# The steps of one-pass edge attention: written out instead of looped, in a four-layer graph network

### What is the reference?

```python
Q = (x @ Wq).reshape(n, H, D)      # n = 6250, H = 8, D = 32
K = (x @ Wk).reshape(n, H, D)
V = (x @ Wv).reshape(n, H, D)
scores = jnp.einsum('ehd,ehd->eh', Q[dst], K[src]) * SCALE
attn_max = jnp.zeros((n, H), scores.dtype).at[dst].max(scores)
w = jnp.exp(scores - attn_max[dst])
attn_sum = jnp.zeros((n, H), w.dtype).at[dst].add(w)
w = w / (attn_sum[dst] + 1e-08)
msg = V[src] * w[:, :, None]
out = jnp.zeros((n, H, D), msg.dtype).at[dst].add(msg)
```

### What was edited?

The loop of 16 rounds is gone: TensorE, ScalarE and DVE have all 54 steps written out one after the other. Semaphore targets and offsets that were computed from the loop's counter become constants. The steps themselves, their order on each engine and all data are the same. The loops of GpSimd and of SyncE stay.

```diff
-        STEP_LOOPS = (TURNS - 2) // 3
-
-        def steps_of(eng, step, st=None, per=0):
-
-            step((0, 0), True, False, False)
-            step((0, 1), True, True, False)
-            with eng.Fori(0, STEP_LOOPS) as i:
-                if st is not None:
-                    st.enter(i, per)
-                for c in range(3):
-                    step((i, 2 + c), True, True, True)
-                if st is not None:
-                    st.leave(STEP_LOOPS)
-            for n in range(2 + 3 * STEP_LOOPS, TURNS):
-                step((0, n), True, True, True)
-            step((0, TURNS), False, True, True)
-            step((0, TURNS + 1), False, False, True)
+        def steps_of(step):
+
+            for n in range(TURNS + 2):
+                step((0, n), n < TURNS, 1 <= n <= TURNS, n >= 2)
@@ attention_tensor
-            steps_of(pe, step)
+            steps_of(step)
@@ attention_scalar
-            steps_of(act, step)
+            steps_of(step)
@@ attention_vector
-        LINK_STEPS = 7
-            steps_of(v, step, st, 3 * LINK_STEPS)
+            steps_of(step)
```

### Where does the old version spend its time?

One profiled execution on the slowest core, in us unless ns is written; L12 is line 12 of the kernel. 1 busy time (PEld: TensorE's weight loads), 2 busy tenths in 40 slices (PEclk: granted clock), 3 DMA queues, 4 the chain that ended last, 5 costly groups with the idle time before them and its releaser, 6 DMA issues.

```text
span 8228.0 us, 152540 instructions
## 1 busy us (share of the span) xinstructions
PE 6233.3 (76%) x35779; PEld 4522.3 (55%) x35780; DVE 4617.2 (56%) x12390; ACT 2222.8 (27%) x5372; POOL 1847.4 (22%) x2226
## 2 busy tenths in 40 slices
PE   5466666799986899979999866666666746787776
PEld 4111111587976787858788654444444634454454
DVE  8899999512122212151111578888888565666666
ACT  0366666301000000020000144444442212333333
POOL 0100000000000000000000155555551006777740
PEclk5555555798988898979999989999998877666678
DMA  1244444454978684525554277777773004444431
GB/s 58 75 132 132 132 132 132 143 204 152 366 280 331 275 304 175 199 72 199 183 201 169 97 258 249 237 245 253 235 249 102 0 12 118 125 126 122 125 87 56
DMA packets 675551, 1387.64 MB, mean 169 GB/s; under 512 B 149278, under 2 KB 523086, under 8 KB 623819
## 3 DMA queue, kind: packets, MB, share of 16 engines
q1 hardware_dynamic: 565232, 1053.06, 36.6%
q0 software_dynamic: 107904, 330.32, 13.2%
q10 hardware_dynamic: 2178, 2.08, 0.1%
HBM read 1183.73 MB, written 202.18 MB: 168 GB/s over the span
## 4 chain that ended last, share of the span: by engine, by line
PE 43%; DVE 20%; issue 16%; DMA 8%; DVEq 6%; POOL 4%; ACT 3%; SPq 0%; ACTq 0%; POOLq 0%
PE bank L1049 24%; PE bank L2025 6%; PE bank L1150 4%; DMA ACC<-joins_d 4%; DVE arena L875 2%; DVE arena L902 2%; POOL X L1341 2%; DVE ACC L1599 1%; DMA X<-kv_table,arena 1%; PE bank L1131 1%; ACT arena L871 1%; DVE arena L648 1%; PE bank L856 1%; POOL arena L1341 1%; PE bank L1991 1%
## 5 line engine op out<-in xcount | busy, mean ns | idle before, releaser
L1049 PE MATMUL bank<-arena 128*128 128x384 bf16 (+2 forms) x9800 | 1342.4, 298 | 142.7 <-DVE arena L1021 113.7
L1096 DVE TENSOR_REDUCE node_max<-bank 128x128 f32<-128x384 f32 (+2 forms) x392 | 169.6, 433 | 2096.6 <-PE bank L1054 2096.6
L1049 PEld LDWEIGHTS bank<-arena 128*128 128x128 f16 x9800 | 1168.9, 145 | 300.4 <-DVE arena L1021 115.4
L1049 PE MATMUL bank<-arena,ACC 128*128 128x384 bf16 (+2 forms) x9800 | 1054.3, 269 | 105.2 <-DMA ACC<-joins_d 52.6
L856 PE MATMUL bank<-arena 128*128 128x392 f16 x1568 | 776.3, 505 | 387.5 <-DVE arena L875 240.4
L1049 PEld LDWEIGHTS bank<-arena,ACC 128*128 128x128 f16 x9800 | 957.3, 149 | 194.6 <-DVE arena L1021 44.6
L1174 ACT ACTIVATE arena<-bank 128x256 f32<-128x256 f32 (+3 forms) x600 | 202.3, 337 | 2638.4 <-PE bank L1131 2429.4
L1964 POOL DMA_INDIRECT arena<-xp_table,arena x832 | 830.7, 998 | 286.4 <-issue 256.5
L2025 PE MATMUL bank<-arena 128*128 128x258 f32 x1664 | 719.9, 576 | 203.3 <-DVE ACC L2172 138.4
L871 ACT CAST arena<-bank 128x392 f16<-128x392 f32 x1568 | 749.6, 486 | 458.3 <-DVE arena L902 215.3
L1167 POOL COPY arena<-ACC 128x256 f32 (+3 forms) x250 | 80.6, 324 | 3362.9 <-DVE ACC L1100 2772.2
(11 more groups left out here) (423 smaller groups left out, 9413.0 us busy)
## 6 DMA issues: line engine op xcount, KB each, us to landing
arena<-counts_d SPq DMA_DIRECT2D x200, 1568.0 KB, 6.1
ACC<-counts_d SPq DMA_DIRECT2D x200, 1568.0 KB, 6.9
counts_d<-arena SPq DMA_DIRECT2D x1568, 98.0 KB, 1.7
arena<-seqb_d SPq DMA_DIRECT2D x105, 512.0 KB, 5.9
dlast<-q_table SPq DMA_DIRECT2D x278, 128.0 KB
X<-q_table SPq DMA_DIRECT2D x278, 128.0 KB
norm_work<-q_table SPq DMA_DIRECT2D x138, 128.0 KB
ACC<-q_table SPq DMA_DIRECT2D x138, 128.0 KB
```

The lines of the kernel that those rows point to most:

```text
L1049: m = pe.matmul(got[:, 0:3 * w], weights[:, s, :], hsplit[:, s * 3 * w:(s + 1) * 3 * w], start=(s == 0), stop=(extra_rows and s == TILES - 1))
```

### How long did it take before?

| | |
|---|---|
| time before, median of 3 | 8222.84 us (8215.82 to 8224.61) |
| the profiled execution's own time | 8229.73 us |
| its span in the trace | 8228.0 us |
| mean granted TensorE clock | 0.802 |
| busy, whole span | PE 6233.3, DVE 4617.2, ACT 2222.8, POOL 1847.4 us |
| steps of the attention | about 4780 to 6269 us |
| stretch 6127 to 6153 us (26 us) | PE 18.75, DVE 24.13, ACT 12.50, POOL 15.73 us busy; DMA share 0.84 |
| stretch 5241 to 5326 us (85 us) | PE 57.40, DVE 72.43, ACT 37.86, POOL 48.12 us busy; DMA share 0.79 |

### Did it help?

Faster: a run takes 1.2% less time than it did.

The written-out kernel took 8118.5 us (median of 4 runs, 8115.6 to 8131.4) against 8223.7 us for the kernel before in the same comparison: 105 us less, a ratio of 0.9875 with a 95% interval of 0.9858 to 0.9892. The forecast was 8100 us, between 8070 and 8132.

A forecast was written before the change was run, and what follows sets the result against it. The prediction took DVE, closely followed by the gathers, to bound the attention's steps. Removing 15 seams (116 us), plus a small weight for the faster written-out pace, gave 8222.8 - 123 = 8100 us, between 8070 and 8132.

The forecast's parts named there:

- DVE's pause at the jump back of its loop: Attention, between two rounds: DVE's scaling of ACC idle with nothing to wait for, 15 times, about 6.2 us each, 92.8 us.
- Removing the pauses gains what they cost: Attention, between rounds: a seam costs 7.7 us, somewhat more than its idle time, and 15 of them 116 us.
- The pace of 24.92 us of the last written-out steps: Steps 50 and 51: at their pace a seam would be worth 10.8 us, the whole 162 us; given small weight.
- Part is given back to gathers: Attention's ring: without pauses DVE may wait more for gathers, already 29.8 us in 14 times for one half; no price.
- The rival, code coming in too slowly for 54 written-out steps: Attention: instruction fetch beside gathers adds 3 us a turn, 144 us over 48 turns, giving 8250 us; chance of slower 0.03.

### Why was the prediction right, and which terms were mis-sized?

**The main cause: DVE's pause at the jump back of its loop.** Once in a round of three steps, 15 times, DVE stood still for about 6.2 us before the first operation of the next round, with nothing to wait for. The timeline of the kernel before around one such place (start us, length us, engine and line, operation; in brackets the idle time before it), DVE first, then TensorE and ScalarE:

```profile
5241.70 0.43 DVE L1599 TENSOR_TENSOR ACC<-ACC,bank 128x264 f32 x1 [0.21 <-DVE ACC L1599]
5248.50 0.43 DVE L1588 TENSOR_TENSOR ACC<-ACC,node_max 128x256 f32 x1 [6.37 <-issue]
...
5240.42 0.59 PE L1405 MATMUL bank<-norm_work,arena 128*128 128x256 f32 x2
5240.85 0.59 PE L1405 MATMUL bank<-ACC,arena 128*128 128x256 f32 x2
5249.74 2.12 PE L1439 MATMUL bank<-arena 128*128 128x264 f32 x4 [8.29 <-DVE arena L1606]
...
5239.05 0.30 ACT L1508 ACTIVATE node_max<-moments 128x8 f32<-128x8 f32 x1
5239.52 1.15 ACT L1468 ACTIVATE arena<-arena,ones 128x1024 f32<-128x1024 bf16 x1 [0.17 <-issue]
```

The products of line 1405 at 5240.42 us already belong to TensorE's next round and follow without a gap; ScalarE begins its round at 5239.52 us after 0.17 us. Only DVE pauses, and TensorE then waits 8.29 us for DVE's result. With DVE's steps alone written out the kernel fell from 8228.0 to 8108.1 us (ratio 0.9857, 0.9840 to 0.9873); with those of TensorE and ScalarE alone it stayed (8226.4 us, 0.9996), its pauses of 91.5 us untouched. That isolates the cause.

**What the pause is.** It is most likely DVE fetching code after the jump. The packets of the instruction queues over the attention speak for it. First the kernel before, then the one with DVE alone written out, then the one with TensorE and ScalarE alone written out (packets, MB, share of the DMA engines):

```profile
q14 instruction: 101, 0.83, 0.2%
q8 instruction: 5, 0.08, 0.0%
```

```profile
q14 instruction: 48, 0.39, 0.1%
q8 instruction: 5, 0.08, 0.0%
```

```profile
q14 instruction: 113, 0.93, 0.2%
q8 instruction: 35, 0.57, 0.1%
```

Writing DVE's steps out makes its code longer and yet takes 53 packets away: looped, DVE brought parts of its body in again in every round. And the packets lie where the pauses are: each of the 15 pauses holds exactly one packet of q14, which lies 2 to 4 us before DVE's first operation, in the kernel before, in the looped one with half of the gathers and in the looped one with 64 instructions put ahead. For the pause of the timeline above (5242.13 to 5248.50 us), the view of the DMA queues from 5244.5 to 5246.5 us has:

```profile
q14 instruction: 1, 0.01, 1.0%
```

With half of the gathers, and so less traffic beside it, the pause was 5.1 us in place of 6.2. What DVE does with its registers ahead of the scaling of ACC is a rival; but it loads the same registers in every step, and inside the rounds that operation stood idle for at most 0.9 us. Bookkeeping at the jump itself was not tested apart. The other queue, q8, carried 5 packets with TensorE and ScalarE looped and 35 with both written out. The two were not written out apart; taken as TensorE's, q8 says that its loop was kept and not brought in again. The Trainium skill, Runtime: NRT & Kernel Launch, section "Instruction fetch mechanics", states that a taken branch to a page outside the two that are held must fetch it before execution goes on, and that TensorE's instruction memory is four times that of most engines; the trace agrees, with 6.2 us at DVE's jump and no gap at TensorE's. An estimate by that page of the Trainium skill (two blocks of 256 instructions held) would have DVE's loop spared where its 422 instructions lie in two blocks; with DVE's code shifted by 64 instructions so that by such a count they would, the pauses stayed at 91.1 us in 15 times. So either the count of the blocks from the program's start or that reading of the page doesn't hold for this loop, and why this body is fetched anew stays open.

**Removing the pauses gains what they cost: right in direction, too large a term.** The forecast priced a seam, the place between two rounds where the loop jumps back, at 7.7 us: 85.60 us for a round less three turns of 25.96 us, a turn read from one pair of neighbouring gather waits. The mis-sized term is that price, and in it the turn. The pair was a low sample: of the eleven such pairs inside rounds in the chain of waits, between 25.96 and 28.76 us apart, it is the shortest. By the starts of its scaling of ACC, DVE took 26.39 us for a turn inside a round and 32.76 us for one with a jump back, so a seam was worth 6.4 us and 15 of them 96 us, where the forecast had 116. Written out, the turns took 26.65 us, 0.26 us more than inside the rounds, which over 45 turns takes 12 us off again: 84 us by this sum, and 83 us measured, 5.5 us a seam. With DVE alone written out the turns took 26.41 us, and the attention gained 97.2 us. The pace of 24.92 us of the last written-out steps, which added 7 us to the forecast, was not reached in the mean: it belongs to the end of the pass.

**Part is given back to gathers: the waits grew, but how much of the gain they took is not shown.** DVE's waits for gathers rose from 44.4 + 22.4 = 66.8 us before to 67.7 + 32.2 = 99.9 us after, and to 57.8 + 28.4 = 86.2 us with DVE alone written out. The forecast named this and gave it no price. Against it stand small waits that the seams had brought with them, for products of TensorE and in short pieces of "issue": 28.5 us before, 8.8 us after. Together with the pauses that makes 93.2 + 19.7 - 33.1 = 80 us, near the 83 us measured. With only half of the gathers issued DVE waited for none, and writing the steps out gained 89.5 us of attention for 76.8 us of pauses; the rest is mostly in the turn right behind a jump back, which took 25.9 us looped and 24.8 us written out. So a seam costs about 1 us more than its pause, and with all gathers the longer waits for rows take back about that or some more: the attention gained 10.1 us less than its pauses in one such pair of kernels, and 4.0 us more in the other.

**A later stage gained too: missed.** The edge sums of the fourth layer, not touched by the change, took 1091.5 us in place of 1118.1 us. It is unlikely to be chance: 1116.7, 1118.1 and 1119.6 us in the three kernels with DVE looped and unshifted, 1090.7, 1091.5 and 1092.3 us in the three with DVE written out. A quarter of the gain is from there, and it nearly made up for the seams that were priced too high. That the time fell into the forecast's range is luck to this extent: without those 27 us it would have been about 8145 us, above the 8132 us where the range ends. The waits that shrank there are those of DVE for TensorE's products (187.0 us before, 158.5 after). The loop of that stage lies behind the written-out steps in DVE's code. The place of the code goes with such changes: with every loop left and 64 instructions put ahead of DVE's steps the stage took 1089.4 us, with 4 put ahead 1101.7 us. That it is the cause in the written-out kernel is the likeliest reading and not shown. The 4612 instructions that the written-out steps add are, in the blocks of 256 instructions of that page of the Trainium skill, the same shift as 4, and yet 4 gave only 16 of the 27 us; and the pauses ahead of its scaling were as long after (74.6 us) as before (75.3 us). The kernel with 64 shortened them to 31.3 us, so it came to the same length by another way. The granted clock of the stage goes with its length: 0.67 to 0.69 where it took 1117 to 1120 us, 0.71 where it took 1102, 0.73 to 0.74 where it took 1089 to 1092. Which of the two brings the other, and what links either with the written-out steps, stays open.

**The rival, code coming in too slowly for 54 written-out steps: it did not happen.** The rival put a pause of 3 us into each turn; DVE shows no wait on "issue" between 4900 and 6060 us in the written-out kernel, and its turns are 0.26 us longer than those inside the rounds of before.

### What carries over to other kernels?

Look at the seam of a hardware loop on every engine: an idle "issue" once in a round, before the first operation, on the engine that bounds the loop, was worth about its length times the jumps here, and writing out that one engine's steps took it all (8108.1 us) while the other engines' steps could stay looped. Price a turn by the mean over many turns without their pauses, and not by one pair: the 0.43 us between 25.96 and 26.39 us, three times a round and 15 rounds, made most of the 20 us by which the seams were priced too high. Where another wait already stands close behind, expect it to grow. And since whole stages changed by 16 to 29 us here when an engine's code was shifted by some instructions, judge a change of code length stage by stage.

### What did the runs show of the hardware that was not expected?

- A jump back is not costly as such: it took DVE 6.2 us, ScalarE 0.17 us, and TensorE's products went on without a gap.
- The pause was longer with more traffic around it: 6.2 us in the mean of 15 with all gathers (DMA share 0.76 over the attention), 5.1 us with half of them (0.59).
- With a loop at another place in DVE's code, pauses inside its rounds came and went: 64 more instructions ahead of it took 14 packets of instructions (101 to 87) and about 21 us out of the attention, 4 more put a further pause of 2.8 us, 15 times, into it.
